# Graph attention kernel: peaks, reciprocals, spreads and projections in other slots, and five matmuls ahead of a subtraction at some group ends

### What does this kernel compute?

```python
def _gat_conv(x, src, dst, W, a_src, a_dst, b, n):
    h = x @ W
    al_s = h @ a_src
    al_d = h @ a_dst
    e = jax.nn.leaky_relu(al_s[src] + al_d[dst], NEG_SLOPE)
    m = jax.ops.segment_max(e, dst, num_segments=n)
    ex = jnp.exp(e - m[dst])
    denom = jax.ops.segment_sum(ex, dst, num_segments=n)
    alpha = ex / (denom[dst] + EPS)
    out = jax.ops.segment_sum(alpha[:, None] * h[src], dst, num_segments=n)
    return out + b
...
h = jnp.maximum(_layernorm(x, axis=-1), 0.0)
...                                   # three dense layers, relu after two
for i in range(9):
    h = jax.nn.relu(_gat_conv(h, src, dst, conv_W[i], conv_att_src[i], conv_att_dst[i], conv_b[i], n))
...                                   # three dense layers, relu after two
return x + jax.nn.sigmoid(h)
```

### Which lines change?

On GpSimd the addition that makes `early_shift` goes behind the split into columns. On VectorE the peaks and the reciprocals go ahead of the slot's maxima; the peaks stand at the slot of the turn instead of one later. On TensorE, where the older of the two tiles that a pair adds closes a group, all five matmuls of that tile are issued before the pair's second subtraction, instead of one. The tables move the turns of largest values, columns and rows by one or two slots (one set earlier), stretch the chain of the first three chunks by up to four slots, put two reciprocals one slot earlier and deal the maxima out anew.

```diff
--- before.py
+++ after.py
@@ -1723,18 +1723,13 @@
                         at = 2 * PARTED * l + PARTED + c
                         pool.wait_ge(shift_step, at)
                         nc.gpsimd.tensor_tensor(early_rest[:, c, :, :], rest, early_rest[:, c, :, :], ALU.subtract).then_inc(shift_step, 1)
-                        pool.wait_ge(shift_step, at + 1)
-                        if l:
-
-                            pool.wait_ge(fall_ready, PARTED * (l - 1) + c + 1)
-                        nc.gpsimd.tensor_tensor(early_shift[:, c, :], early_rest[:, c, 0, :], early_rest[:, c, 1, :], ALU.add).then_inc(shift_ready, 1)
                     if G:
 
                         pool.wait_ge(dst_turned, G)
                     nc.gpsimd.tensor_tensor(cols(0), rest, nothing[:, :, :], ALU.add).then_inc(dst_step, 1)
                     pool.wait_ge(dst_step, 4 * G + 1)
-                    if c < PARTED and first == 0:
-                        pool.wait_ge(shift_step, 2 * PARTED * l + c + 1)
+                    if c < PARTED:
+                        pool.wait_ge(shift_step, 2 * PARTED * l + (PARTED if first else 0) + c + 1)
                     nc.gpsimd.tensor_tensor(rest, rest, cols(0), ALU.subtract).then_inc(dst_step, 1)
                     pool.wait_ge(dst_step, 4 * G + 2)
                     nc.gpsimd.tensor_tensor(cols(1), rest, nothing[:, :, :], ALU.add).then_inc(dst_step, 1)
@@ -1742,6 +1737,13 @@
                     nc.gpsimd.tensor_tensor(rest, rest, cols(1), ALU.subtract).then_inc(dst_step, 1)
                     pool.wait_ge(dst_step, 4 * G + 4)
                     nc.gpsimd.tensor_tensor(cols(2), rest, nothing[:, :, :], ALU.add).then_inc(dst_cols_ready, 1)
+                    if c < PARTED and first:
+
+                        pool.wait_ge(shift_step, at + 1)
+                        if l:
+
+                            pool.wait_ge(fall_ready, PARTED * (l - 1) + c + 1)
+                        nc.gpsimd.tensor_tensor(early_shift[:, c, :], early_rest[:, c, 0, :], early_rest[:, c, 1, :], ALU.add).then_inc(shift_ready, 1)
 
                 split_columns(0, 0)
                 split_columns(0, 1)
@@ -1852,18 +1854,18 @@
                     if n % 2 == 0:
                         for k in PAIRS[n // 2]:
                             mask(k)
+                    for k, g, (turn, turn_back, spread_at) in turned_at(n):
+                        if n == turn:
+                            columns(k, g)
+                    for k, c, at, when in finished_at(n, RECIPROCALS):
+                        if at == when:
+                            reciprocals(k, c)
                     for m, (at, t, a, b) in enumerate(maxima_of(l)):
                         if at == slot:
                             take_max(l, m)
                     for m, (at, t, a, b) in enumerate(MAXIMA if l + 1 < LAYERS else ()):
                         if at + SLOTS == slot:
                             take_max(l + 1, m)
-                    for k, g, (turn, turn_back, spread_at) in turned_at(n):
-                        if n == turn + 1:
-                            columns(k, g)
-                    for k, c, at, when in finished_at(n, RECIPROCALS):
-                        if at == when:
-                            reciprocals(k, c)
                     if l == LAYERS - 1 and slot in ADD_X:
                         add_x(ADD_X.index(slot))
                 reciprocals(LAYERS - 1, CHUNKS - 1)
@@ -2058,7 +2060,8 @@
                                 spread_row(k, g)
                         if n == pair[0]:
                             adding = add_tiles([m - LAG for m in pair if m >= LAG])
-                            next(adding, None)
+                            for _ in range(PER if pair[0] - LAG in GROUP_ENDS else 1):
+                                next(adding, None)
                     run(adding)
                 run(add_tiles(range(PAIRS[-1][0] - LAG + len(PAIRS[-1]), LAYERS * SLOTS)))
                 run(finish_decoder(CHUNKS - 1))
@@ -2267,15 +2270,15 @@
 GROUP_ENDS = {SLOTS * l + slot for l in range(LAYERS) for slot in range(SLOTS)
               if PLACES[slot][2] == GROUPS[PLACES[slot][0]][2] - 1}
 
-ROW_TURNS = ((113, 118, 120), (122, 127, 129), (145, 150, 152), (153, 159, 161), (163, 169, 171), (187, 192, 194), (206, 211, 213))
+ROW_TURNS = ((114, 118, 121), (122, 127, 130), (144, 149, 152), (154, 159, 162), (164, 169, 172), (188, 193, 196), (208, 213, 216))
 FIRST_TURNS = ((), (5, 9, 11)) + tuple(tuple(at - SLOTS for at in row) for row in ROW_TURNS[2:])
-FINISH_PE = ((53, 55, 55, 55, 56, 56, 60), (72, 74, 74, 74, 75, 75, 79), (90, 92, 92, 92, 93, 93, 97),
+FINISH_PE = ((53, 56, 56, 56, 57, 57, 62), (73, 76, 76, 76, 77, 77, 82), (92, 95, 95, 95, 96, 96, 101),
              (107, 109, 109, 109, 110, 110, 131), (133, 135, 135, 135, 136, 136, 141))
-FINISH_ACT = ((52, 55, 55, 56, 59), (71, 74, 74, 75, 78), (89, 92, 92, 93, 96), (106, 109, 109, 110, 130), (132, 135, 135, 136, 140))
-DECODER_PE = tuple((p, p + 3, p + 5, p + 7) for p in (53, 72, 90, 107))
-DECODER_ACT = tuple((p - 1, p + 1, p + 3, p + 5) for p in (53, 72, 90, 107))
-ADD_X = tuple(p + 9 for p in (53, 72, 90, 107))
-RECIPROCALS = (48, 56, 80, 105, 130)
+FINISH_ACT = ((52, 57, 57, 58, 61), (72, 77, 77, 78, 81), (91, 96, 96, 97, 100), (106, 110, 110, 111, 130), (132, 135, 135, 136, 140))
+DECODER_PE = tuple((p, p + 3, p + 5, p + 7) for p in (53, 73, 92, 107))
+DECODER_ACT = tuple((p - 1, p + 1, p + 3, p + 5) for p in (53, 73, 92, 107))
+ADD_X = tuple(p + 9 for p in (53, 73, 92, 107))
+RECIPROCALS = (48, 56, 80, 104, 129)
 
 
 def place(n):
@@ -2305,12 +2308,12 @@
 
 
 ONE, TWO, THREE, ALL = WIDE, 2 * WIDE, 3 * WIDE, NODES
-MAXIMA = (spaced(across(0, 0, TWO) + across(0, TWO, ALL)[0:3], 59 - SLOTS, 76 - SLOTS)
-          + spaced(across(1, 0, TWO) + across(0, TWO, ALL)[3:5] + across(1, TWO, ALL)[0:2], 76 - SLOTS, 94 - SLOTS)
-          + spaced(across(2, 0, TWO) + across(1, TWO, ALL)[2:5] + across(2, TWO, ALL)[0:2], 94 - SLOTS, 117 - SLOTS)
-          + spaced(across(3, 0, ONE), 117 - SLOTS, 122 - SLOTS) + spaced(across(3, TWO, THREE), 122 - SLOTS, 4)
-          + spaced(across(3, ONE, TWO), 4, 10) + spaced(across(2, TWO, ALL)[2:3], 10, 12)
-          + spaced(across(4, 0, ONE), 12, 17) + spaced(across(4, ONE, TWO), 17, 23)
+MAXIMA = (spaced(across(0, 0, TWO) + across(0, TWO, ALL), 59 - SLOTS, 79 - SLOTS)
+          + spaced(across(1, 0, TWO) + across(1, TWO, ALL)[0:4], 79 - SLOTS, 98 - SLOTS)
+          + spaced(across(2, 0, TWO) + across(1, TWO, ALL)[4:5] + across(2, TWO, ALL)[0:3], 98 - SLOTS, 117 - SLOTS)
+          + spaced(across(3, 0, ONE), 117 - SLOTS, 122 - SLOTS) + spaced(across(3, TWO, THREE), 122 - SLOTS, 5)
+          + spaced(across(3, ONE, TWO), 5, 11)
+          + spaced(across(4, 0, ONE), 11, 16) + spaced(across(4, ONE, TWO), 16, 23)
           + spaced(across(2, TWO, ALL)[3:5] + across(4, TWO, THREE), 23, 36)
           + spaced(across(3, THREE, ALL) + across(4, THREE, ALL), 36, 59))
 MAXIMA_FIRST = ([(-2, *piece) for p in range(3) for piece in across(p, 0, ONE)]
```

### What did one profiled run look like?

One profiled execution on the slowest core, in us unless ns is written; L12 is line 12 of the kernel. 1 busy time (PEld: TensorE's weight loads), 2 busy tenths in 40 slices (PEclk: granted clock), 3 DMA queues, 4 the chain that ended last, 5 costly groups with the idle time before them and its releaser, 6 DMA issues.

```text
span 2316.0 us, 41156 instructions
## 1 busy us (share of the span) xinstructions
PE 2036.3 (88%) x16242; PEld 1845.8 (80%) x16242; DVE 1930.9 (83%) x2385; ACT 1894.1 (82%) x2581; POOL 364.7 (16%) x711
## 2 busy tenths in 40 slices
PE   5675588989999999989999998998999989999997
PEld 3665477888888888878888888888888878888885
DVE  7798899988898989888898898798889888898442
ACT  2898466988898888878889888898888878888884
POOL 2000012111111211121112112111121121112000
PEclk8655698999999999999999999999999999999997
DMA  4000000000000000000000000000000000000000
GB/s 107 1 1 2 1 1 1 1 1 2 1 1 2 1 2 1 2 1 2 1 2 1 1 1 2 1 1 1 3 1 1 3 1 1 1 10 1 12 24 18
DMA packets 20513, 12.81 MB, mean 6 GB/s; under 512 B 4123, under 2 KB 19698, under 8 KB 20314
## 3 DMA queue, kind: packets, MB, share of 16 engines
q1 hardware_dynamic: 14308, 7.84, 1.3%
q10 hardware_dynamic: 5782, 1.87, 0.5%
q0 software_dynamic: 224, 0.40, 0.1%
HBM read 6.90 MB, written 3.20 MB: 4 GB/s over the span
## 4 chain that ended last, share of the span: by engine, by line
PE 33%; issue 23%; DVE 15%; ACT 13%; POOL 6%; DVEq 0%; POOLq 0%; ACTq 0%
PE psum L1978 21%; DVE ring L1823 7%; DVE largest L1799 6%; ACT psum L2135 6%; PE psum L1959 5%; ACT ring L2142 4%; PE psum L1929 2%; DVE peak L1807 2%; PE psum L1894 2%; POOL node_major L1707 1%; ACT dst_rows L2109 1%; PE psum L1879 1%; POOL dst_cols L1744 1%; POOL held_sums L1700 1%; PE psum L1946 1%
## 5 line engine op out<-in xcount | busy, mean ns | idle before, releaser
L1978 PE MATMUL psum<-hidden,ring 125*125 125x129 f32 x11250 | 1510.1, 281 | 32.7 <-ACT held_sums L2159 22.3
L1978 PEld LDWEIGHTS psum<-hidden,ring 125*125 125x125 f32 x11250 | 1354.9, 191 | 109.6 <-issue 45.3
L1823 DVE SCALAR_TENSOR_TENSOR ring<-psum,counts 125x625 f32<-125x625 f32 x1125 | 867.8, 804 | 301.8 <-PE psum L1959 296.7
L2135 ACT ACTIVATE psum<-drop_row,al_drop 125x625 f32<-125x625 f32 x1125 | 851.3, 784 | 247.7 <-DVE ring L1823 244.5
L1799 DVE SCALAR_TENSOR_TENSOR largest<-counts,al_tiny,largest 125x625 f32<-125x625 int8 (+2 forms) x640 | 848.3, 1327 | 4.9
L2142 ACT ACTIVATE ring<-ring 125x1250 f32<-125x1250 f32 x563 | 694.8, 1234 | 0.9 <-DVE ring L1823 0.8
L1959 PE MATMUL psum<-dst_rows,src_rows 125*125 125x512 bf16 x2250 | 497.8, 303 | 37.9 <-ACT psum L2135 35.8
L1959 PEld LDWEIGHTS psum<-dst_rows,src_rows 125*125 125x125 bf16 x2250 | 272.0, 138 | 60.1 <-ACT psum L2135 45.1
L429 PE MATMUL psum<-code_hot,lane_hot 128*125 128x100 bf16 x784 | 102.7, 312 | 43.0 <-DVE code_hot L373 43.0
L1707 POOL TENSOR_TENSOR node_major<-held_sums,denom 125x640 f32<-125x640 f32 x45 | 75.8, 1684 | 407.2 <-DVE denom L1836 407.2
L429 PEld LDWEIGHTS psum<-code_hot,lane_hot 128*125 128x125 bf16 x784 | 95.3, 212 | 50.4 <-DVE code_hot L373 50.4
(11 more groups left out here) (162 smaller groups left out, 1124.3 us busy)
## 6 DMA issues: line engine op xcount, KB each, us to landing
hidden<-in_x ACTq DMA_DIRECT2D x5, 280.0 KB
windows_d<-packed SPq DMA_DIRECT2D x1, 1400.0 KB
hidden<-in_x SPq DMA_DIRECT2D x5, 280.0 KB
out<-hidden SPq DMA_DIRECT2D x5, 280.0 KB
weights<-in_L_gnn_conv_W SPq DMA_DIRECT2D x1, 576.0 KB, 6.6
att<-in_L_gnn_conv_att_src SPq DMA_DIRECT2D x1, 576.0 KB, 7.0
att<-in_L_gnn_conv_att_dst SPq DMA_DIRECT2D x1, 576.0 KB, 6.9
layer_weights<-in_L_gnn_conv_W SPq DMA_DIRECT2D x8, 64.0 KB, 1.8
```

The source lines that it names most:

```text
L1823: nc.vector.scalar_tensor_tensor(out=ring[0:LANES, n % RING, :], in0=bent(n), scalar=0.0, in1=counts[:, t, chunk_columns(c)], op0=ALU.min, ...
L1978: last = nc.tensor.matmul(sums(i), ring[0:LANES, n % RING, LANES * i:LANES * (i + 1)], hidden[0:LANES, l % 2, t, :], start=first and i % 3 ...
L2135: nc.scalar.activation(bent(n), drop_row[:, G % ROWS_KEPT, :], ACT.Relu, bias=al_drop[:, l % 2, t, 0:1]).then_inc(bent_ready, 1)
```

### How fast was the old version?

| what | us |
|---|---|
| time, median of three runs (lowest to highest) | 2317.95 (2317.0 to 2319.27) |
| the profiled execution, its span | 2318.05, 2316.0 |
| TensorE busy in 450 to 900 us of the span (450 us) | 417.05 |
| VectorE, ScalarE busy in the same 450 us | 391.22, 386.45 |
| VectorE idle before masks (L1823), waiting for subtractions, whole span | 296.7 |
| ScalarE idle before bending (L2135), waiting for masks, whole span | 244.5 |
| VectorE idle before peaks (L1807), waiting for the turn, whole span | 1.5 |
| TensorE idle before projections (L1894), waiting for L2072, whole span | 7.3 |
| TensorE idle before the turn L1906, waiting for GpSimd, whole span | 6.5 |

### What did the forecast say?

The prediction took TensorE to bound the layers and summed shortened waits, 12 + 8 + 8 + 5 = 33 us, keeping about a third, 12 us: 2306 us, with a range of 2290 to 2322 us.

### What happened to the run time?

Change in run time: -1.0%.

The kernel after took 2293.98 us (median of four runs, 2293.28 to 2295.48) against 2317.47 us for the kernel before: a ratio of 0.9898 with a 95% interval of 0.9881 to 0.9916. It is 23.5 us faster; 12 us were forecast.

What follows compares the result with a forecast made beforehand.

Steps and rivals of the forecast that it cites:

- TensorE bounds the layers, so its idle time is what counts: Middle of the span: TensorE is busy 417.05 of 450 us, ahead of VectorE with 391.22 and ScalarE with 386.45.
- Peaks ahead of the maxima and a later turn: TensorE's wait for GpSimd's columns: the chain gets some three microseconds more, so 12 of 19.8 us go.
- The two reciprocals a slot earlier: TensorE's wait for GpSimd's divided sums: reciprocals a slot earlier and ahead of the maxima take 8 of 19.7 us.
- Stretched tables: TensorE's waits for projections and their turns, 7.3 and 6.5 us: the stretched tables take 8 of these 13.8 us.
- Five matmuls ahead of the subtraction: At 30 group ends, TensorE's wait for the copy of the sums, 22.1 us: 5 us gained; the mask isn't moved.
- about a third of the 33 us of waits is kept, 12 us: Whole kernel: engines that were covered become the limit in many places, so 12 us of the summed 33 count.
- The other side, 2331 us: Second subtraction of 30 pairs 1.1 us later delays masks; earlier reciprocals hold VectorE: 33 us lost against 20 gained; slower 0.17.

### Why the prediction had the direction and half the size

The main cause of the faster time is VectorE's order: peaks and reciprocals ahead of the running maxima. With nothing else changed, the kernel before went from about 2317 to 2280.2 us, some 37 us; the rest of the change together gave 14 of it back, and 23.5 us remained. In the profiled span 10.9 us of the gain are idle time of TensorE, and 13.6 us are busy time for the same instructions (2036.3 to 2022.7 us), at a mean granted clock of 0.939 against 0.934. The parts don't add up: out of the kernel after, the peaks put back alone cost 16.2 us and the reciprocals alone 1.0.

Point by point:

- **TensorE bounds the layers, so its idle time is what counts.** Half right. With the peaks alone moved, the whole 19.8 us that TensorE waited for GpSimd's columns went and the time fell by 19.9 us, but the two agree by chance. TensorE's idle time fell by 12.8 us, since its waits for ScalarE grew (for the bending from 25.0 to 29.5 us, for the copied columns from 18.0 to 23.5), and its busy time fell by 8.4.
- **Peaks ahead of the maxima and a later turn bring 12 of the 19.8 us that TensorE waits for GpSimd's columns.** Too small, and half of the mechanism was missing. Most turns of columns do not come later, as it was read: of the seven in the table, two do (by one and two slots), one comes a slot earlier and four stay. The row went without any table changed, so the earlier place of the peaks was enough. What the forecast didn't see is what a step of GpSimd's split of the peaks into columns costs: one that starts under a long running maximum (1875 elements, 2.17 us) takes 2.15 us instead of 0.21 and ends with the maximum, and two steps were caught one after the other at slot 25 of odd layers. At that place the peaks ahead of the maxima let the split run under the masks, where its steps take 0.21 to 0.24 us. Elsewhere steps are still held: from the peaks to the columns GpSimd is busy 125.7 us in all before and 133.4 after, but between 330 and 2230 us of the span TensorE no longer waits for it. The Trainium skill says on the page "SBUF — State Buffer", in the section "Who interferes with whom", that a VectorE instruction with two inputs in SBUF and a GpSimd instruction that reads SBUF contend, and that the one that starts first keeps the other off for its whole length. The trace agrees: the maxima, with two inputs there, held the steps to their own end, and the masks, which read one of theirs from PSUM, did not.
- **The two reciprocals a slot earlier bring 8 of the 19.7 us that TensorE waits for the divided sums.** Too small. On top of the peaks they brought 17.1 us in the kernel before, while the wait fell by 13.0 us, to 6.7. TensorE's idle time fell by 7.1 us of the span and its busy time by 9.3, with the mean granted clock up from 0.937 to 0.941. Behind the 2.64 us wait at slot 107 of layer 5 of the kernel before TensorE stood at half speed, 0.50 to 0.55 granted; but with the peaks moved the same wait in the same layer was followed by a granted clock of 1.00. So what the clock takes is not a fixed part of a wait. In the kernel with the new tables putting the reciprocals back cost 1 us only: idle time rose by 7.9 us, as the wait for the divided sums went from 4.1 to 13.7, and busy time fell by 6.1, for a reason that no run shows.
- **Stretched tables take 8 of 13.8 us of waits for projections and their turns.** The waits did go (7.3 to 1.2 us, and 6.5 us to none in the list), and so did 18.0 us before the spreads, but the tables brought new ones that the prediction didn't look for. They move spreads by up to three slots; three of the seven now came one slot before another turn in the same bank, and TensorE waited 38.6 us for ScalarE's copies of rows, against 8.2 before. With these three spreads put one slot earlier the kernel took 2267.4 us, 26.6 less than with the change as it stands.
- **Five matmuls ahead of the subtraction: 5 us, since the mask in front of the copy isn't moved.** The reason was right, and the gain is nothing: with one matmul ahead again the kernel took 2293.1 us against 2294.0, and at the group end that was looked at it is 2.17 us from the mask to the next group's first matmul either way.
- **VectorE and ScalarE close behind become the limit in many places, so about a third of the 33 us of waits is kept, 12 us.** This is the step that failed: a discount without a row under it, in a sum of waits that put TensorE's busy time at nothing. Waits for ScalarE did grow, but took back less than two thirds: with peaks and reciprocals alone moved, 32.8 us of the two waits went, and TensorE's idle time fell by 19.9 us, since its wait for the bending rose from 25.0 to 37.5 us and that for the copied columns from 18.0 to 23.5. And its busy time fell by another 17.7 us. In the whole change the idle time fell by 10.9 us; that this is near 12 is luck, as the 30.4 us of new waits for copied rows came from the tables, and the 13.6 us of busy time had no term.
- **The other side, 2331 us, by masks delayed at 30 group ends.** It didn't come: with five matmuls ahead or with one the time is the same within 1 us.

Open: the peaks were moved ahead of the maxima and to an earlier slot at once, and so were the reciprocals, so which of the two moves counts is not shown. The `early_shift` addition on GpSimd was not tried alone. Nor is it settled which of the other moved steps and maxima bring the 13 us by which the kernel with the three spreads mended (2267.4) is below the kernel before with peaks and reciprocals moved (2280.2).

### What carries over to other kernels?

When GpSimd does small steps on which TensorE waits, look at what VectorE does in just those microseconds: here a step of 0.2 us under a 2.2 us maximum with two inputs in SBUF (the on-chip memory that arrays lie in) took 2.2 us, so put the producer ahead of such instructions and let the steps run under others. A wait that goes is not worth just its length: here 32.8 us of waits went, other waits took part of that back, so that the engine's idle time fell by 19.9 us, and its busy time fell by 17.7 while the mean granted clock rose from 0.934 to 0.941. So read the idle time and the busy time of the whole span beside the one row, before calling a match a proof. When a table of slots is stretched to take away a wait, look at who next needs the bank: the slot given to one step is taken from the copy behind it.

### What was not expected of the hardware?

- The hold works both ways. In the kernel before, one maximum of 1250 elements took 2.45 us where the next such ones took 1.51; GpSimd had begun its own instruction 0.14 us earlier, and it ended at 1025.98:

```profile
1024.72 1.26 POOL L1691 TENSOR_TENSOR early_sums<-early_sums,rescale 125x645 f32<-125x645 f32 x1
1024.86 2.45 DVE L1799 SCALAR_TENSOR_TENSOR largest<-counts,al_tiny,largest 125x1250 f32<-125x1250 int8 x1
```

- A single wait in a stretch that is otherwise busy was followed by half the clock. Behind the 2.10 us wait at the group's end of the kernel after, ten matmul rows took 2.43 us that take 1.34 at full clock, and the clock granted in those 3 us was 0.55. It is no rule: with one matmul ahead a wait of 1.89 us at the same place was followed by a granted clock of 1.00, and so was the 3.57 us wait for the columns in the kernel before. The stretch behind the 2.10 us wait:

```profile
1010.00:1013.00 3.00, 2.78 (x13) 2.62 (x13) 0.00 (x0) 2.77 (x5) 1.56 (x1) 0.55 0.02 5
```
